# Query, key and value projections and the per-head norm of one layer made one stage, with their work spread over ScalarE, VectorE and GpSimd

## The diff under test

The norm stage fetches the three weights and the gain (`fetch`) while it works, and the layer norm `xin` is written by ScalarE, as x times rstd plus an offset that VectorE prepares, eight tiles at a time behind the high parts of the same tiles. `l2q` and `l2h` become one stage, `qkv_stage`, unrolled over the 32 tiles with three generations of PSUM: TensorE's 12 matmuls a tile are the same; ScalarE squares queries and keys out of PSUM and empties keys and values; VectorE empties queries with both head gains multiplied in, sums the squares by head, and once in eight tiles forms the inverse roots of the eight tiles before and scales their keys; GpSimd scales the queries. Keys are stored in four parts of eight tiles.

```diff
+            elif self.rms_out is not None:
+                m = nc.vector.tensor_scalar(self.rms_out[:, t, :], self.src[:, t, :], self.mv[:, t, 0:1],
+                                            self.rstd2[:, t:t + 1], ALU.subtract, ALU.mult)
             else:
                 m = nc.vector.tensor_scalar(self.out[:, t, :], self.src[:, t, :], self.mv[:, t, 0:1],
                                             first[:, t:t + 1], ALU.subtract, ALU.mult)
-            if self.rms_out is not None:
-                m = nc.vector.tensor_scalar(self.rms_out[:, t, :], self.src[:, t, :], self.mv[:, t, 0:1],
-                                            self.rstd2[:, t:t + 1], ALU.subtract, ALU.mult)
             m.then_inc(self.normed, 1)
+        if self.rms_out is not None:
+            nc.vector.scalar_tensor_tensor(self.off[:, g], self.mv[:, g, 0], -1.0, self.rstd[:, g],
+                                           ALU.mult, ALU.mult).then_inc(self.off_set, 1)
 
     def lo_parts(self, dve, q):
         if self.turned:
...
+        for dst, src in self.fetch:
+            sp.dma_start(dst, src).then_inc(self.fetched, 16)
+        if self.fetch:
+            sp.wait_ge(self.fetched, 16 * len(self.fetch))
         if self.gain is not None:
...
+            if self.rms_out is not None and (n + 1) % (self.GQ // TB) == 0:
+                q = n // (self.GQ // TB)
+                act.wait_ge(self.off_set, q + 1)
+                for t in range(q * self.GQ, (q + 1) * self.GQ):
+                    self.nc.scalar.activation(self.out[:, t, :], self.src[:, t, :], ACT.Identity,
+                                              bias=self.off[:, t:t + 1], scale=self.rstd[:, t:t + 1])
...
-def head_norm_stage(nc, g, name, q, k, q_gain, k_gain, heads, scale, k_out):
...
+def qkv_stage(nc, g, name, hi, lo, wf, gains, q_gain, k_gain, q, k_rows, kv):
...
+    HEADS, dh, QT, QN, AHEAD = 16, D // 16, 8, NT // 8, 3
+    scale = dh ** -0.5
     with Stage(nc, name) as st:
+        A = [st.ps(f"A{i}") for i in range(AHEAD)]
+        V = [st.ps(f"V{i}") for i in range(AHEAD)]
         with nc.Block() as block:
             @block.sync
             def _(sp):
                 for i, v in enumerate((q_gain, k_gain)):
+                    sp.dma_start(head_gain[i][:, :], v.rearrange("(o d) -> o d", o=1).to_broadcast([P, dh])
+                                 ).then_inc(gain_in, 16)
+                rows = kv.rearrange("b (u p) n -> (b u) p n", p=P)
+                parts = kv.rearrange("b (u p) n -> p (b u) n", p=P)
+                def keep_keys(n):
+                    sp.wait_ge(k_done, n + 1)
+                    sp.dma_start(parts[:, n * QT:(n + 1) * QT, 0:D], k_rows[:, n * QT:(n + 1) * QT, :]
+                                 ).then_inc(k_kept, 16)
+                for t in range(NT):
+                    sp.wait_ge(v_left, t + 1)
+                    sp.dma_start(rows[t, :, D:2 * D], vb[t % 4][:, :]).then_inc(v_kept[t % 4], 16)
+                    if t % QT == 4 and t >= QT:
+                        keep_keys(t // QT - 1)
+                keep_keys(QN - 1)
+                sp.wait_ge(k_kept, QN * 16)
+                for i in range(4):
+                    sp.wait_ge(v_kept[i], NT // 4 * 16)
+            @block.tensor
+            def _(pe):
+                pe.wait_ge(w_lo, 1)
+                for t in range(NT):
+                    if t >= AHEAD:
+                        pe.wait_ge(q_left, t - AHEAD + 1)
+                        pe.wait_ge(k_left, t - AHEAD + 1)
+                    for ps, a, b, done in ((A[t % AHEAD], 0, 2 * D, a_done), (V[t % AHEAD], 2 * D, 3 * D, v_done)):
+                        if done is v_done and t >= AHEAD:
+                            pe.wait_ge(v_left, t - AHEAD + 1)
+                        n = 0
+                        for x, w in ((hi, wh), (hi, wl), (lo, wh)):
+                            for k in range(KD):
+                                m = pe.matmul(ps[:, 0:b - a], x[:, k, t * P:t * P + P], w[:, k, a:b], start=(n == 0),
+                                              stop=(n == 3 * KD - 1))
+                                n += 1
+                        m.then_inc(done, 1)
             @block.scalar
             def _(act):
+                act.wait_ge(w_scaled, KD)
+                nc.scalar.activation(wh[:, :, :], wf[:, :, :], ACT.Copy, scale=WS).then_inc(w_hi, 1)
+                def root(n):
+                    act.wait_ge(mean_set, n + 1)
+                    v = slice(n * QT, (n + 1) * QT)
+                    nc.scalar.activation(rt[:, v, :], ms[:, v, :], ACT.Sqrt).then_inc(rooted, 1)
+                for t in range(NT):
+                    n = t // QT
+                    act.wait_ge(a_done, t + 1)
+                    if t >= 2:
+                        act.wait_ge(reduced, t - 1)
+                    nc.scalar.activation(sq[t % 2][:, :], A[t % AHEAD][:, :], ACT.Square).then_inc(squared, 1)
+                    nc.scalar.activation(k_rows[:, t, :], A[t % AHEAD][:, D:2 * D], ACT.Copy, scale=1.0 / WS
+                                         ).then_inc(k_left, 1)
+                    act.wait_ge(v_done, t + 1)
+                    if t >= 4:
+                        act.wait_ge(v_kept[t % 4], t // 4 * 16)
+                    nc.scalar.activation(vb[t % 4][:, :], V[t % AHEAD][:, 0:D], ACT.Copy, scale=1.0 / WS
+                                         ).then_inc(v_left, 1)
+                    if t % QT == 0 and n:
+                        root(n - 1)
+                root(QN - 1)
+            @block.gpsimd
+            def _(pool):
+                for n in range(QN):
+                    pool.wait_ge(rt_set, n + 1)
+                    for t in range(n * QT, (n + 1) * QT, 2):
+                        v = q[:, t:t + 2, :].rearrange("p t (h d) -> p t h d", d=dh)
+                        nc.gpsimd.tensor_tensor(out=v, in0=v,
+                                                in1=rt[:, t:t + 2, 0:HEADS].unsqueeze(3).to_broadcast(
+                                                    [P, 2, HEADS, dh]), op=ALU.mult).then_inc(q_done, 1)
             @block.vector
             def _(dve):
+                for k in range(KD):
+                    nc.vector.tensor_scalar(wf[:, k, :], wf[:, k, :], gains[:, k:k + 1], None, ALU.mult
+                                            ).then_inc(w_scaled, 1)
+                dve.wait_ge(w_scaled, KD)
+                dve.wait_ge(w_hi, 1)
+                nc.vector.scalar_tensor_tensor(wl[:, :, :], wf[:, :, :], WS, wh[:, :, :], ALU.mult, ALU.subtract
+                                               ).then_inc(w_lo, 1)
+                dve.wait_ge(gain_in, 32)
+                nc.vector.scalar_tensor_tensor(head_gain[0][:, :], head_gain[0][:, :], scale, head_gain[1][:, :],
+                                               ALU.mult, ALU.mult).then_inc(row_set, 1)
+                dve.wait_ge(row_set, 1)
+                nc.vector.tensor_copy(q_row[:, :, :], head_gain[0][:, :].unsqueeze(1).to_broadcast([P, HEADS, dh])
+                                      ).then_inc(row_set, 1)
+                dve.wait_ge(row_set, 2)
                 steps = [0]
                 def then(m):
                     m.then_inc(step, 1)
                     steps[0] += 1
                     dve.wait_ge(step, steps[0])
+                def mean(n):
+                    dve.wait_ge(reduced, (n + 1) * QT)
+                    v = ms[:, n * QT:(n + 1) * QT, :]
+                    nc.vector.tensor_scalar(v, v, 1.0 / (dh * WS * WS), RMS2_EPS, ALU.mult, ALU.add
+                                            ).then_inc(mean_set, 1)
+                def norm(n):
+                    dve.wait_ge(rooted, n + 1)
+                    s = slice(n * QT, (n + 1) * QT)
+                    y, m, e = rt[:, s, :], ms[:, s, :], z[:, s, :]
+                    then(nc.vector.reciprocal(y, y))
+                    then(nc.vector.tensor_tensor(e, y, y, ALU.mult))
+                    then(nc.vector.tensor_tensor(e, e, m, ALU.mult))
+                    then(nc.vector.tensor_scalar(e, e, -0.5, 1.5, ALU.mult, ALU.add))
+                    nc.vector.tensor_tensor(y, y, e, ALU.mult).then_inc(rt_set, 1)
+                    dve.wait_ge(rt_set, n + 1)
+                    dve.wait_ge(k_left, (n + 1) * QT)
+                    v = k_rows[:, s, :].rearrange("p t (h d) -> p t h d", d=dh)
+                    nc.vector.tensor_tensor(v, v, rt[:, s, HEADS:2 * HEADS].unsqueeze(3).to_broadcast(
+                        [P, QT, HEADS, dh]), ALU.mult).then_inc(k_done, 1)
+                for t in range(NT):
+                    dve.wait_ge(k_left, t + 1)
+                    nc.vector.scalar_tensor_tensor(q[:, t, :], A[t % AHEAD][:, 0:D], 1.0 / WS,
+                                                   q_row[:, :, :].rearrange("p h d -> p (h d)"), ALU.mult, ALU.mult
+                                                   ).then_inc(q_left, 1)
+                    dve.wait_ge(squared, t + 1)
```

(54 more changed lines are left out.)

## What the kernel has to compute

```python
x = x + _L2_ffn_ref(_layernorm(x, axis=-1), ...)

def _L2_ffn_ref(x, n1_w, ..., wq, wk, wv, wo, qn_w, kn_w, ...):
    HEADS, HD = 16, 16
    def _rms(x, w):
        return x * jax.lax.rsqrt(jnp.mean(x * x, axis=-1, keepdims=True) + EPS) * w
    h = _rms(x, n1_w)
    heads = lambda w_: (h @ w_.T).reshape(B, T, HEADS, HD).transpose(0, 2, 1, 3)
    q = _rms(heads(wq), qn_w)          # norm over the 16 columns of each head
    k = _rms(heads(wk), kn_w)
    v = heads(wv)
    scores = jnp.einsum('bhqd,bhkd->bhqk', q, k) * HD ** (-0.5)
    ...
```

## Baseline

| what | value |
|---|---|
| median of 3 runs | 3394.63 us (3392.06 to 3397.68) |
| profiled execution, its own time | 3395.66 us |
| its span | 3393.9 us |
| busy over the span: PE, DVE, ACT, POOL | 76%, 69%, 34%, 27% |
| first statistics of `l2m` | 1872.5 us |
| last VectorE instruction of `l2m` ends | 1920.1 us |
| weights loaded, first gain multiply of `l2q` starts | 1926.0 us |
| the two gain multiplies, ScalarE's high part, VectorE's low part | 1.15, 1.48, 1.76 us |
| first matmul of `l2q` / last emptying instruction starts | 1930.6 us / 1997.0 us |
| first square of `l2h` / last scaling ends, about | 1999.7 us / 2060.7 us |
| first reload of keys and values in `l2s` issued | 2061.6 us |
| ScalarE PSUM to SBUF, 128x512 / 128x256 | 597 / 382 ns |
| GpSimd TENSOR_TENSOR over 128x512 | 1164 ns |
| 1024 KB load, issue to landing | 8.0 us |

### Profiler output for the unedited kernel

How to read it: one execution, slowest core, us unless ns; L and a number is a source line. 1 busy time by engine, 2 the same in 40 slices (tenths; PEclk the granted TensorE clock), 3 DMA queues, 4 the chain that set the end, 5 groups by cost and what they waited for, 6 DMA issues and landing times. The chain is left out here.

```text
span 3393.9 us, 59215 instructions
## 1 busy us (share of the span) xinstructions
PE 2565.8 (76%) x21316; PEld 1672.3 (49%) x21316; DVE 2356.9 (69%) x6032; ACT 1168.0 (34%) x2018; POOL 923.8 (27%) x1305
## 2 busy tenths in 40 slices
PE   1997266999705598997899455995799999679952
PEld 1443244666503367884466332444465556446641
DVE  6998644666458655665777778997666555777768
ACT  0885334333101222112366123772222222226601
POOL 3441451110170341115554104871000000034102
PEclk9998588999957699998899676998899999889975
DMA  3330466222230136666410012100100000011001
GB/s 104 114 130 29 157 212 231 75 75 75 75 99 4 49 132 239 229 216 197 154 51 21 22 37 94 41 21 4 60 20 1 1 1 1 4 46 45 14 12 50
DMA packets 158124, 266.74 MB, mean 79 GB/s; under 512 B 22603, under 2 KB 106105, under 8 KB 151844
## 3 DMA queue, kind: packets, MB, share of 16 engines
q1 hardware_dynamic: 131172, 186.97, 16.4%
q0 software_dynamic: 17904, 76.23, 6.7%
q10 hardware_dynamic: 8784, 0.04, 0.2%
HBM read 175.25 MB, written 88.34 MB: 78 GB/s over the span
## 5 line engine op out<-in xcount | busy, mean ns | idle before, releaser
L1340 ACT ACTIVATE l2e_hf<-l2e_H 128x512 f32<-128x512 f32 x208 | 124.2, 597 | 376.1 <-PE l2e_H L1296 376.1
L1376 DVE CAST l2e_hh<-l2e_hf 128x512 f16<-128x512 f32 x208 | 88.8, 427 | 127.1 <-ACT l2e_hf L1340 112.0
L645 DVE TENSOR_REDUCE l0a_mx<-l0a_S 128x2 f32<-128x512 f32 x256 | 164.4, 683 | 12.5 <-PE l0a_S L487 11.9
L1296 PE MATMUL l2e_H<-l2o_hi,l2e_w 128*128 128x512 f16 x576 | 151.9, 382 | 14.9 <-DVE l2e_w L1352 14.9
L594 ACT ACTIVATE l0a_pf<-l0a_ST 128x512 f32<-128x512 f32 x256 | 145.9, 598 | 41.3 <-PE l0a_ST L501 35.6
L216 POOL TENSOR_TENSOR l3in_n_rstd<-l3in_n_sq,all_mhalf 128x8 f32<-128x8 f32 x4 | 7.1, 1768 | 558.2 <-DVE l3in_n_sq L146 558.2
L641 DVE CUSTOM_DVE_ANT_0 l2s_masked<-l2s_S,l2s_mq 128x128 f32<-128x128 f32 (+1 forms) x512 | 150.7, 349 | 6.5 <-PE l2s_S L487 6.0
L1296 PE MATMUL l2e_H<-l2e_hh,l2e_w 128*128 128x512 f16 x640 | 155.2, 379 | 0.0
L1296 PE MATMUL l1e_H<-l1b_hi,l1e_w 128*128 128x256 f16 (+1 forms) x936 | 145.4, 275 | 7.9 <-DMA l1e_w<-packed,all_second_weight_row 7.9
L1378 DVE TENSOR_TENSOR l2e_hl<-l2e_hf,l2e_hh 128x512 f16<-128x512 f32 x208 | 144.0, 692 | 7.2
L1340 ACT ACTIVATE l0e_hf<-l0e_H 128x512 f32<-128x512 f32 x128 | 76.4, 597 | 206.2 <-PE l0e_H L1296 206.2
(11 more groups left out here) (696 smaller groups left out, 7473.0 us busy)
## 6 DMA issues: line engine op xcount, KB each, us to landing
l0e_wf<-in_L_ffn_w SPq DMA_DIRECT2D x16, 1024.0 KB, 8.0
rows<-l0a_zeros SPq DMA_DIRECT2D x16, 640.0 KB, 6.0
l1u_rb<-rows SPq DMA_DIRECT2D x20, 512.0 KB, 5.3
results<-l1e_y SPq DMA_DIRECT2D x39, 256.0 KB, 3.1
packed<-l0d_wp SPq DMA_DIRECT2D x8, 1088.0 KB
l0a_kv<-in_ctx SPq DMA_DIRECT2D x16, 512.0 KB, 4.1
rows<-l0a_zeros SPq DMA_DIRECT2D x16, 512.0 KB, 4.9
l0d_p_cx<-in_ctx SPq DMA_DIRECT2D x16, 512.0 KB, 4.9
```

What stands on the lines that cost most here:

```text
L645: m = nc.vector.tensor_reduce(mx[h % 2][:, :, i], ps[:, :].rearrange("p (u k) -> p u k", u=TB), AX.X, ALU.max)
L1296: mm = pe.matmul(bank[0:fn, :], W[par][0:kn, at + k * wd + f0:at + k * wd + f0 + fn], X, start=(done == 0), stop=(done == k_all - 1))
L1340: nc.scalar.activation(hf[q % 4][0:fn, :], pair_of(q, lay)[0][0:fn, :], lay.func, scale=1.0 / WS).then_inc(acted, 1)
L1376: nc.vector.tensor_copy(high, v).then_inc(hi_done, 1)
```

## A guess before measuring

Three successive stages, limited by VectorE, TensorE and VectorE, were to leave TensorE the limit of the merged stage at 2 us a tile; -10 - 5 + 6 - 48 = -57 us gave 3338 us, range 3325 to 3354 us.

## On the chip

Faster: a run takes 1.7% less time than it did.

The changed kernel took 3338.35 us (median of 8 runs, 3333.22 to 3340.99) against 3394.61 us before (8 runs): a ratio of 0.9832, 95% interval 0.9821 to 0.9843, or 56.3 us less. The profiled execution's span is 3336.5 us.

A forecast was written before the change was run, and what follows sets the result against it.

The forecast's parts named there:

- main step: Head norm work, third of three successive stages, joins the matmul stage; only the last eight tiles' chain remains: 48 us gained.
- the stretch behind the matmuls: From last matmul to the end: 64 us shrink to about 16 us, the last eight tiles' sum, root, VectorE work and store.
- the last store of keys: At the end of the merged stage: storing 1 MB of keys takes some 7 us, by the 1024 KB load.
- The norm: First stage, limited by VectorE: about 10 us gained as ScalarE takes over the layer norm writes.
- the 32 writes: Layer norm writes in the first stage: VectorE loses all of them, 13.1 us, and ScalarE has room.
- The eight writes at the end: ScalarE's last eight layer norm writes, about 0.4 us each, stand behind the last high parts: some 2.5 us come back.
- The weights: Between last norm instruction and first matmul, 10.5 us: weights are already there, so the wait goes, about 5 us.
- The stall: Merged stage: VectorE's 5.5 us piece per eight tiles outlasts three PSUM generations; 2 us of stall three times, 6 us.
- The rival, that VectorE would become the limit: Merged stage: VectorE needs 3.8 us a tile or more, 57 us more, near 3395 us; same 0.01, slower 0.02.
- The other half of that rival: Merged stage: GpSimd's scaling and VectorE hold each other up on SBUF, helping raise VectorE to 3.8 us a tile.

## Looking back

### Why the prediction was right

It was right in the time (3338 us forecast, 3338.35 us measured) and in its main step. That it came within 1 us is luck: the norm stage gained 4.4 us less than forecast and the stretch behind the matmuls 4.4 us more.

**The main cause: the head norm runs under the matmuls.** Before, sums, roots and scaling of queries and keys stood behind the last matmul and took 65.8 us to the next stage's first load, with TensorE idle; after, 13.4 us stand there. That most of this is the overlap, and not the lighter load of VectorE, was tested: with all of the head norm put behind the last tile, each engine keeping the tasks that the change gave it, the kernel took 3378.2 us instead of 3338.4 us, and the stretch of these stages grew by 39.6 us, two thirds of the 58.3 us that the change took off it. Some 7 us of the 39.6 us are costs of that edit (smaller squares, and GpSimd holding up VectorE), by an estimate from its waits and group times; the overlap stays the largest part without them. With only roots and scaling put behind, the stretch grew by 16.4 us, so by difference the other 23.2 us belong to squares and sums.

**The stretch behind the matmuls was forecast to shrink by 48 us, from 64 to 16 us, and shrank by 52.4 us, from 65.8 to 13.4 us.** The 64 us count from the last emptying of PSUM and not from the last matmul, 1.8 us too few. In the remnant the mis-sized term is the last store of keys, put at 7 us by a load of 1024 KB that takes 8.0 us to land. The four stores of 1024 KB took 4.5 to 6.2 us, median 4.6 us, and the last one 4.5 us (the tile's view of the changed kernel; the issue on the queue, then the landing of all four):

```profile
L1822 SPq DMA_DIRECT2D self_kv<-l2j_k x4: 371/434/435, 1952.4 to 1998.8; - x4
...
DMA to landing us min/median/max: 4.5/4.6/6.2
```

The last store, issued at 1998.8 us, lands at 2003.3 us, and GpSimd's queries of the last group end at 1996.53 + 6.21 = 2002.7 us. Two chains close this stretch, 0.6 us apart, of which the forecast named one.

**The norm was forecast at 10 us less and got 5.6 us less.** That VectorE was the limit is right: with the layer norm written by VectorE again the stage took 47.6 us, as before. Two things were wrong. The 13.1 us of the 32 writes are a sum of durations; these instructions start about 0.32 us apart and last 0.41 us, so that VectorE's busy time fell by 10.3 us only. And the forecast had no wait for the high parts that stand behind eight writes on ScalarE's queue; VectorE waits 2.4 us for them, 1.9 us more than before. The eight writes at the end were forecast to cost 2.5 us and cost 2.8 us, although one takes 0.594 us, or 0.51 us when eight follow each other (4.05 us for eight), and not the 0.4 us that was reckoned: 1.2 us of them lie beside VectorE's last low parts. The Trainium skill, "ScalarE: Activation LUTs", section "What ACT_TABLE_LOAD costs", says that an instruction with scale and bias as constants takes 186 ns + 0.833 ns an element, that each per-partition operand adds about 93 ns, and that successive ones overlap by about 93 ns. By that rule, an estimate for 256 elements and two such operands is 585 ns, and 492 ns from one to the next; the trace agrees with its 594 and 506 ns. For the copies of keys and values with a constant scale the same rule gives an estimate of 399 ns, and the trace has 378 and 392 ns.

**The weights, forecast at 5 us, gave 5.7 us.** With the load put back at the start of the merged stage, the gap between norm and first matmul was 11.1 us instead of 4.8 us. A load that depends on nothing in the stage before can be issued there, where the DMA engines were idle (a share of 0.00 before).

**The stall, forecast at 6 us, was 5.4 us, and from the cause that was named.** TensorE stays the limit at 2 us a tile, and three times VectorE's group of instructions for eight tiles runs longer than three generations of PSUM last. With a fourth generation the 384 matmuls took 65.3 us instead of 70.6 us, and the kernel 3331.7 us.

**The rival, that VectorE would become the limit, was far off, farther than the forecast saw.** VectorE was busy 48.8 of 70.6 us beside the matmuls, 1.5 us a tile, where 1.7 us was reckoned. With VectorE emptying keys and values as well, it was busy 68.0 of 76.5 us and the kernel took 3343.6 us. So ScalarE's emptying of keys and values is worth about 6 us of the stretch, more than half of it because TensorE's granted clock fell after two of its three waits. Nor did ScalarE load its table for each root: the merged stage shows one table load, 1.28 us. The other half of that rival, that GpSimd and VectorE hold each other up, does happen (below), but in the changed kernel it is GpSimd that waits.

What stays open is the 7.0 us between the stretch behind the matmuls before (65.8 us) and the same stretch with the head norm late (58.8 us). Three things that differ there were not tried alone: the dropped pass over the queries with the gains, their scaling on GpSimd, and the merging of the two stages itself. The last is no small rival. Before, VectorE stood idle between its last emptying and its first work of the head norm stage, for the barrier and the load of the head gains (its group of 1999 to 2063 us; the idle time is the 5.3):

```profile
L1813 DVE SCALAR_TENSOR_TENSOR l2h_gain<-l2h_gain 128x16 f32<-128x16 f32 x1 | 0.2, 176 | 5.3 <-DMA l2h_gain<-in_L_ffn_kn_w 5.3
```

### What to carry to other kernels

When a stage of VectorE and ScalarE work follows a stage of matmuls tile by tile, and both engines have room beside the matmuls, put it under them by groups of tiles: here the overlap was worth 39.6 us, by the run without it, and that after a price of 5.4 us of stall, which one more generation of PSUM took away again. Reckon an engine's share from the distance of starts or from the busy time of a window, not from mean durations, which here were a fifth too high for independent instructions (1.91 us for four that took 1.58 us). Before work goes to an idle engine, look at what its queue already holds: what is put ahead of an instruction that others wait for gives back part of the gain (2.4 us of waiting here), and so does what comes last in a stage, as far as it outlasts the rest (2.8 us here).

### What the runs showed of the hardware

GpSimd and VectorE do hold each other up in SBUF, one instruction at a time. In the changed kernel GpSimd's multiply over 128x512 takes 1.05 to 3.16 us: the long one is the first of each four, which starts with VectorE's scaling of keys. The timeline at the last group:

```profile
1996.48 2.29 DVE L1930 TENSOR_TENSOR l2j_k<-l2j_k,l2q_rt 128x2048 f32<-128x2048 f32 x1
1996.53 6.21 POOL L1884 TENSOR_TENSOR l2i_q<-l2i_q,l2q_rt 128x512 f32<-128x512 f32 x4 [8.10 <-DVE l2q_rt L1926]
```

The four take 6.21 us and not 4 x 1.05 us = 4.2 us; the 2.0 us more are about VectorE's 2.29 us. The other way round it was seen when the roots of all groups followed each other: VectorE's TENSOR_SCALAR over 128x256 took 1.03 us instead of 0.29 us, and a TENSOR_TENSOR with both inputs in SBUF 1.16 us instead of 0.43 us, while GpSimd multiplied; the TENSOR_TENSOR ahead of it took 0.51 us, and the reciprocal (1.75 us) was not touched. Nor were VectorE's emptying instructions, with one input in PSUM (0.41 to 0.43 us throughout). The Trainium skill, "SBUF — State Buffer", section "SBUF: two separate sides", has this as an exclusive lock that is held for the whole instruction, between GpSimd and VectorE instructions in a 2-port mode or with two inputs in SBUF; these numbers agree for the instructions with two inputs, and no run here shows in which mode the TENSOR_SCALAR ran.

TensorE's granted clock was at the lower of its two levels (1.2 of 2.4 GHz, 0.50 in the view of windows) when the matmuls began, after TensorE had waited 11.3 us for the parts of the weights: in the changed kernel 0.50 from 1920.3 to 1924 us, and 1.00 from 1925 us to the last matmul, through three waits of 2.35, 1.54 and 1.54 us. With VectorE emptying keys and values the waits were 2.61, 2.82 and 2.35 us; the clock stayed at 1.00 after the first and fell to 0.50 for some us after the second and the third. Why 2.35 us were followed by a fall in one kernel and not in the other, no run here shows. What the fall cost is in TensorE's busy time for the same 384 matmuls, 68.7 us instead of 65.1 us.
